# Score maxima of an attention block: one tile and one transpose, four transfers by destination row

## What was changed

`mparts` held one 128 x 128 tile per query tile, in which each head had 32 columns and used two of them; four transposes turned them side by side into one bank. Now all 32 columns (two row halves, two parts, two heads, four query tiles) stand side by side in one 128 x 128 tile, and one transpose turns it. The copy to `mrows` takes 32 partitions by 128 columns in place of 128 by 512. The four transfers each fill one row of the queries (both heads of that half) from eight rows of 128 elements, in place of two rows of one head from two rows of 512 elements; each still moves 4 KB. The two GpSimd instructions that write the parts keep their number and their 128 x 16 elements, in another order.

```diff
@@ -145,8 +145,8 @@
         kparts1 = (mrows[:, :].bitcast(F32R), ow[:, :, :].rearrange("p k c -> p (k c)").bitcast(F32R))
         maxes = sb("maxes", [P, 2, QT, G, NSC])
         maxs = sb("maxs", [P, QT, G])
-        mparts = sb("mparts", [P, QT, P])
-        mcols = mparts[:, :, :].rearrange("p t (g w) -> p t g w", g=G)
+        mparts = sb("mparts", [P, P])
+        mcols = mparts[:, 0:HALVES * QT * G].rearrange("p (r j h t) -> p r j h t", r=2, j=HALVES, h=GP)
         rden = sb("rden", [P, QT, G])
         stats = sb("stats", [P, NSC * ST, 6])
         meanvar = sb("meanvar", [P, NSC * ST, 2])
@@ -454,9 +454,7 @@
             def place_max(b):
                 i, bank = lend(("place", b))
                 e.wait_ge(s_mparts, 2 * (b + 1))
-                for q in range(QT):
-                    ins = e.transpose(bank[:, q * P:(q + 1) * P], mparts[:, q, :], ident[:, :])
-                ins.then_inc(s_filled[i], 1)
+                e.transpose(bank[:, 0:P], mparts[:, :], ident[:, :]).then_inc(s_filled[i], 1)
 
             def score_tile(b, kt, g):
                 n = (b * KT + kt) * G + g
@@ -1009,7 +1007,7 @@
                     e.wait_ge(s_mrows, G * 16 * b)
                 else:
                     e.wait_ge(s_kout[NSC - 1], HALVES * 16)
-                e.copy(mrows[:, :], bank).then_inc(s_emptied[i], 1)
+                e.copy(mrows[0:HALVES * QT * G, 0:P], bank[0:HALVES * QT * G, 0:P]).then_inc(s_emptied[i], 1)
 
             def exponentials(b, kt):
                 for g in range(G):
@@ -1226,11 +1224,11 @@
                     i, k = USE["place", b - 1]
                     e.wait_ge(s_filled[i], k + 1)
                 e.wait_ge(s_combined, b + 1)
-                e.tensor_scalar(mcols[:, :, :, 0].bitcast(F32R), maxs[:, :, :], 1.0, 1.0, ALU.mult, ALU.mult) \
+                whole = maxs[:, :, :].rearrange("p t (h r) -> p r h t", r=2)
+                e.tensor_scalar(mcols[:, :, 0, :, :].bitcast(F32R), whole, 1.0, 1.0, ALU.mult, ALU.mult) \
                     .then_inc(s_mparts, 1)
                 e.wait_ge(s_mparts, 2 * b + 1)
-                e.tensor_tensor(mcols[:, :, :, 1], maxs[:, :, :], mcols[:, :, :, 0], ALU.subtract) \
-                    .then_inc(s_mparts, 1)
+                e.tensor_tensor(mcols[:, :, 1, :, :], whole, mcols[:, :, 0, :, :], ALU.subtract).then_inc(s_mparts, 1)
 
             def ternary(done, w, t1, t2, wstat, scaled):
                 e.tensor_scalar(t1, w, wstat[:, 1:2], None, ALU.is_gt).then_inc(s_tern, 1)
@@ -1331,7 +1329,7 @@
 
             e.memset(half[:, :], -0.5).then_inc(s_init, 1)
             e.memset(xnT[:, :, 0:1], 0.0).then_inc(s_init, 1)
-            e.memset(mparts[:, :, :], 0.0).then_inc(s_init, 1)
+            e.memset(mparts[:, :], 0.0).then_inc(s_init, 1)
             e.memset(values[:, :, :, D:VW], 1.0).then_inc(s_init, 1)
             e.memset(sel[:, :, :, :].bitcast(F32), 0.0).then_inc(s_init, 1)
             e.wait_ge(s_init, 5)
@@ -1421,10 +1419,12 @@
                 e.wait_ge(s_emptied[i], k + 1)
                 if b >= SLOTS:
                     e.wait_ge(s_score, G * KT * (b - SLOTS + 1))
-                for g in range(G):
-                    at = ROW_TILE * (g % 2) + SPLIT
-                    e.dma_start(queries_raw[at:at + HALVES, b % SLOTS, g // 2, :], mrows[32 * g:32 * g + HALVES, :]) \
-                        .then_inc(s_mrows, 16)
+                for r in range(2):
+                    for j in range(HALVES):
+                        at = ROW_TILE * r + SPLIT + j
+                        n = GP * QT * (HALVES * r + j)
+                        e.dma_start(queries_raw[at:at + 1, b % SLOTS, :, :].rearrange("r h (t n) -> r (h t) n", t=QT),
+                                    mrows[n:n + GP * QT, 0:P]).then_inc(s_mrows, 16)
 
             def load_fc(f):
                 if f < FT:
```

## The program it belongs to

```python
q = x @ q_w.T + q_b
xd = lax.conv_general_dilated(xd, conv_w, window_strides=(2,), padding=[(1, 1)], feature_group_count=C, ...)
k = xd @ k_w.T + k_b
v = xd @ v_w.T + v_b
...
att = jnp.einsum('bhnd,bhmd->bhnm', q, k) * scale
att = jax.nn.softmax(att, axis=-1)
out = jnp.einsum('bhnm,bhmd->bhnd', att, v)
out = out.transpose(0, 2, 1, 3).reshape(B, N, C)
return out @ out_w.T + out_b
```

```python
x = x + attention(layernorm(x))
x = x + ffn(layernorm(x))
```

## Baseline

| What | Value |
|---|---|
| time, median of 3 runs | 1699.02 us (1697.98 to 1705.67) |
| profiled execution, its own time | 1697.24 us |
| its span | 1695.1 us |
| granted TensorE clock, mean | 0.993 of full speed |
| busy: TensorE (PE) | 1639.6 us, 97% |
| busy: VectorE (DVE) | 1356.4 us, 80% |
| busy: ScalarE (ACT) | 1269.6 us, 75% |
| busy: GpSimd (POOL) | 383.0 us, 23% |

### Its profile

One profiled execution on the slowest core, in us unless ns is written; L12 is line 12 of the kernel. 1 busy time (PEld: TensorE's weight loads), 2 busy tenths in 40 slices (PEclk: granted clock), 3 DMA queues, 4 the chain that ended last, 5 costly groups with the idle time before them and its releaser, 6 DMA issues.

```text
span 1695.1 us, 35991 instructions
## 1 busy us (share of the span) xinstructions
PE 1639.6 (97%) x13330; PEld 694.3 (41%) x13330; DVE 1356.4 (80%) x1388; ACT 1269.6 (75%) x2341; POOL 383.0 (23%) x494
## 2 busy tenths in 40 slices
PE   5999999999999999999999999999999999999997
PEld 3534333444434443344434444344434444344435
DVE  7778889887799878987799877988789877987504
ACT  6456778787688777887787777877777876877783
POOL 8344223123002320123101320023201230013200
PEclk9989999999999999999999999999999999999998
DMA  6621121101020010101001010201001010200000
GB/s 185 107 61 47 51 70 51 33 2 20 1 45 2 2 20 15 33 2 21 2 25 22 1 20 8 39 2 21 2 14 33 2 20 2 45 2 1 2 26 13
DMA packets 32587, 45.29 MB, mean 27 GB/s; under 512 B 4340, under 2 KB 19076, under 8 KB 32404
## 3 DMA queue, kind: packets, MB, share of 16 engines
q1 hardware_dynamic: 32416, 43.00, 11.2%
HBM read 27.68 MB, written 14.68 MB: 25 GB/s over the span
## 4 chain that ended last, share of the span: by engine, by line
PE 91%; ACT 3%; DVE 3%; issue 2%; POOL 0%; DMA 0%; ACTq 0%; DVEq 0%; POOLq 0%
PE bank L487 32%; PE bank L468 27%; PE wide L447 11%; PE bank L567 5%; PE bank L576 4%; ACT ring L1024 2%; PE bank L425 2%; PE bank L545 2%; DVE maxes L757 1%; PE bank L458 1%; PE bank L531 1%; PE bank L413 1%; PE bank L496 1%; PE wide L567 1%; PE bank L588 0%
## 5 line engine op out<-in xcount | busy, mean ns | idle before, releaser
L757 DVE TENSOR_REDUCE maxes<-wide 128x2 f32<-128x1024 f32 x1024 | 1236.0, 1224 | 220.0 <-PE wide L447 219.1
L1024 ACT ACTIVATE ring<-bank 128x512 f32<-128x512 f32 x2011 | 1087.8, 596 | 257.2 <-PE bank L468 173.5
L468 PE MATMUL bank<-queries,keys 50*128 50x512 f32 x2011 | 745.5, 448 | 12.0 <-ACT ring L1024 9.3
L447 PE MATMUL wide<-keys,queries 48*128 48x512 f32 x2048 | 745.0, 450 | 6.3 <-DVE maxes L757 6.1
L487 PE MATMUL bank<-ring,values 128*17 128x256 f32 (+1 forms) x7680 | 628.5, 399 | 3.5 <-ACT ring L1024 2.7
L468 PEld LDWEIGHTS bank<-queries,keys 50*128 50x128 f32 x2011 | 307.9, 185 | 471.3 <-ACT ring L1024 320.2
L447 PEld LDWEIGHTS wide<-keys,queries 48*128 48x128 f32 x2048 | 301.5, 185 | 25.7 <-issue 25.2
L487 PEld LDWEIGHTS bank<-ring,values 128*17 128x17 f32 x7680 | 127.2, 95 | 325.1 <-issue 235.3
L1307 POOL TENSOR_TENSOR relu<-relu 128x512 f32<-128x512 f32 x56 | 58.3, 1042 | 251.0 <-ACT relu L1079 250.7
L1229 POOL TENSOR_SCALAR mparts<-maxs 128x16 fp32r<-128x16 f32 x32 | 7.1, 221 | 475.9 <-DVE maxs L765 456.5
L1311 POOL TENSOR_TENSOR hidden<-relu,hidden 128x512 fp32r<-128x512 f32 x56 | 72.0, 1286 | 4.7
(11 more groups left out here) (143 smaller groups left out, 882.4 us busy)
## 6 DMA issues: line engine op xcount, KB each, us to landing
queries<-q_parts SPq DMA_DIRECT2D x96, 128.0 KB, 4.1
q_parts<-xT_lo SPq DMA_DIRECT2D x30, 256.0 KB, 2.0
x<-x SPq DMA_DIRECT2D x8, 512.0 KB, 6.2
out<-x SPq DMA_DIRECT2D x16, 256.0 KB, 2.2
keys<-k_parts SPq DMA_DIRECT2D x24, 128.0 KB, 4.7
ring<-x SPq DMA_DIRECT2D x2, 1024.0 KB, 6.1
x_slice<-x SPq DMA_DIRECT2D x2, 1024.0 KB, 10.2
queries<-mrows SPq DMA_DIRECT2D x128, 4.0 KB
```

The source lines that it names most:

```text
L447: ins = e.matmul(bank[:, half * BANK:(half + 1) * BANK], queries[rows, b % SLOTS, gp, q * P:(q + 1) * P], keys[rows, b % NG * GP + gp, at ...
L468: e.matmul(bank, keys[rows, b % NG * GP + g // 2, kt * P:(kt + 1) * P], queries[rows, b % SLOTS, g // 2, :]).then_inc(s_score, 1)
L757: e.tensor_reduce(maxes[:, b % 2, q, 2 * gp:2 * gp + 2, at], wide[n % 2][:, :].rearrange("p (j n) -> p j n", j=2), AX_X, ALU.max) \
L1024: e.activation(probs[n % RING], banks[USE["s", n][0]], ACT.Exp).then_inc(s_exp, 1)
```

## Expected

The prediction took TensorE to set the pace where the change acts. From 1699.0 us it took 11.5 us for 32 places, giving 1687.5, and a little more for the first place: 1687 us, 1682 to 1693 in 8 of 10 cases.

## On the chip

New time over old: 0.9933, so faster.

The changed kernel took 1688.16 us (median of 5 runs, 1687.44 to 1689.14), against 1698.19 us before (1697.59 to 1705.67): a ratio of 0.9933, 95% interval 0.9912 to 0.9954. It is 10.0 us faster. Some executions run 4 to 7 us longer at a mean granted clock of 0.988 or 0.989 in place of 0.992 to 0.994 (4 of 23 of the kernel before on the chip of the experiments), which is why a range can reach 1705 us while the medians differ by 10 us. The profiled execution took 1687.89 us, with a span of 1685.8 us and a mean granted clock of 0.994.

A forecast was written before the change was run, and what follows sets the result against it.

The forecast's parts named there:

- TensorE sets the pace, so the time it saves reaches the end: At each place the chain of waits is TensorE's; VectorE idles 0.58 us for it right after, so it can follow.
- A further transpose costs 0.12 us, three save 0.36 us, 32 places 11.5 us: On TensorE at each place, an estimate set below 0.13 and 0.15 us, as the first transpose pays for its start.
- ScalarE's copy adds little: ScalarE's copy after the transposes falls from 0.59 to 0.3 us, which keeps ScalarE from taking over; it isn't last to end.
- The transfers take 2.41 us and have 2.8 us to spare: The small transfers after the copy go out at 540.97, take 2.41 us and are wanted at 546.14.
- The smaller pieces cost some tenths of it, and the earlier copy gives as much back: Smaller transfer pieces may use some tenths of the 2.8 us to spare; the earlier copy returns as much.
- The way to a slower kernel, transfers 3.8 us longer: Quarter-length pieces delay each later block's first score 1 us: 31 us less 11.5 saved, about 1718 us; slower 0.06.

The follow-up runs named there:

- run 4: Not a label of a run: the words belong to "Some executions run 4 to 7 us longer", where "run" is a verb.

## Afterwards

### Why the prediction was right

The main cause: three transposes fewer on TensorE at each of 32 places, on the path that sets the end. (A place is the point, one for each of the 32 blocks, where TensorE transposes the maxima for the next block; 31 lie in the loop, the first ahead of it.) With four transposes put back alone the kernel took 1699.24 us, the time before (1699.63 us on that chip); with the full copy put back alone it kept the gain, at 1688.32 us. The forecast of 1687 us (1682 to 1693) held the 1688.16 us measured. It came that close in part by luck: it forecast a gain of 12 us from a time before of 1699.0 us (three runs), and the gain was 10.0 us from 1698.2 us (five runs).

- *TensorE sets the pace, so the time it saves reaches the end.* Right. VectorE's idle time after a place fell from 0.58 to 0.25 us, just what TensorE saved (0.59 to 0.26 us). The follower's idle time shrank by the leader's saving, which is what one expects when the leader sets the pace; the kernel with four transposes put back, at the time of before, shows it.
- *A further transpose costs 0.12 us, three save 0.36 us, 32 places 11.5 us.* Right in kind, a little high. In the loop the next products start 0.33 us sooner, 0.11 us for each transpose; the 31 places there give 10.2 us by the chain. The first place, at a granted clock of 0.50 (the lower of the two levels, 1.2 GHz) both before and after, gives 0.63 us, more than the others as was forecast. The estimate took 273 ns for one transpose alone, which is the record of one in a row of four. The one that now stands alone has 328 ns, and (0.66 - 0.33) / 3 is the 0.11 us that was measured.
- *The missing microsecond.* By the chain the places give 10.9 us, but the spans of the two profiled executions differ by only 9.3 us, and the medians by 10.0 us. From the second place to the last, 30 blocks took 1460.8 us before (145.05 to 1605.88) and 1452.1 us after (143.88 to 1595.99): 8.7 us less, or 0.29 us a block, although the delay at every place fell by 0.33 us. With four transposes and the full copy both put back, the 28 blocks from the fourth place on took 1354.4 us, against 1345.1 us with the change: 0.33 us a block, so this part may differ from execution to execution. The ends give the other 0.6 us: up to the first place the changed kernel lost 1.05 us (83.48 to 84.53), from there to the second it gained 2.2 us, 0.63 us of it from the transposes, and from the last place on it lost 0.6 us. The granted clock differed in these stretches: 0.66 before and 0.83 after in the 10 us around the first place (82 to 92 us), and 0.83 before and 0.74 after in one stretch of 20 us of the last part. With four transposes and the full copy put back the former is 0.83 as well, so the number of transposes isn't what moved it. No run shows what did, nor that the change causes it.
- *The duration of a transpose in the Trainium skill.* The Trainium skill, TensorE: Matmul & The Clock Gate, Part 4 (PE-mode transpose), gives about 275 ns for a 128 x 128 transpose in one kernel's context; the figure beside it, for one in isolation, is for bf16. The float32 records here lie near it (273 ns in a row of four, 328 ns alone). An estimate from the Trainium skill's figure, three times 275 ns at 32 places, would have been 26 us. Here four such records stand in 0.66 us, so they overlap, and 0.11 us each is what came off the chain.
- *ScalarE's copy adds little.* Right for the time: the copy fell from 0.59 to 0.24 us (0.3 us was the estimate), and the kernel with the long copy is as fast. That the shorter copy was needed to keep ScalarE from taking over was not borne out: with the long copy, too, the exponentials start 1.35 us after the transpose. What the shorter copy gives is time to spare for the transfers behind it. With the long copy and one transpose the narrowest blocks had some 0.4 us left, and in two of 32 blocks TensorE's next score waited for a transfer that landed late, once with 0.42 us idle.
- *The transfers take 2.41 us and have 2.8 us to spare.* Misread. 2.41 us is how long SyncE's queue issues the group of four; the last lands 1.1 us after that, at 544.48 us, and 1.7 us were to spare at this place, 1.0 us in the narrowest blocks.
- *The smaller pieces cost some tenths of it, and the earlier copy gives as much back.* The first half is right: the group takes 2.65 us to issue, and its last landing comes 3.79 us after the first issue in place of 3.51 us. The second half isn't: the transfers start 0.36 us sooner after the transposes (1.10 for 1.46 us), but with 0.33 us less on TensorE they are also wanted 0.36 us sooner (6.27 for 6.63 us). So 1.4 us are left of 1.7, and 0.8 of 1.0 us in the narrowest blocks.
- *The way to a slower kernel, transfers 3.8 us longer.* It did not come near: 0.28 us were added, and with four transposes and the full copy put back, so that only layout and transfers were changed, the kernel took 1699.44 us, no different from before. But it was priced too low: a lengthening of 3.8 us would have outrun 1.0 to 1.7 us to spare by 2 to 3 us a block, not by 1 us.

The stretch of the last part whose granted clock differs, before (us from the span's start, length, busy us and instructions of TensorE, its weight loads, VectorE, ScalarE and GpSimd, then granted clock, DMA share and GB/s):
```profile
1660.00:1680.00 20.00, 14.51 (x56) 11.21 (x56) 11.14 (x25) 6.21 (x11) 2.86 (x8) 0.83 0.00 1
```
and after, in the stretch that answers to it, 10 us earlier:
```profile
1650.00:1670.00 20.00, 14.79 (x53) 11.30 (x52) 10.35 (x23) 6.15 (x11) 2.85 (x8) 0.74 0.00 1
```

### What to carry to other kernels

Price an instruction that is taken away by the delay it gives to the next one on the engine that leads, not by its own record: here a transpose of 273 ns was worth 0.11 us. Look for a sign that the saving will arrive in the idle time of the engine that follows: here VectorE idled 0.58 us, longer than the 0.33 us saved, and at each place the saving came through. A gain on another engine in the same change (a copy 0.35 us shorter, 32 times) can leave the time as it is and still buy room: here it kept the transfers ahead of the product that needs them. And take the time to spare of a transfer from its landing, not from the end of its issue, and in the narrowest block, not in one picked out: here 0.8 us, where one block read from the issues showed 2.5 us.

### What the hardware showed beside this

- A transpose of 128 x 128 float32 that stands alone between other products delays them by 0.26 us, each further one by 0.11 us: the first of a group costs over twice as much as each of the next (0.59 us for four).
- ScalarE's copy from PSUM took 592 ns for 128 partitions by 512 columns and 243 ns for 32 partitions by 128 columns: with a quarter of the columns, and of the partitions, 0.41 of the time.
- Transfers of the same 4 KB took longer to issue in pieces of 512 B than of 2 KB, 634 against 563 ns (medians of 128).
- The last of four such transfers landed 1.1 us after its issue had ended in most blocks, in pieces of either size. There were late ones: up to 1.7 us in the changed kernel and 2.6 us in the one with the full copy.
